# Attention scores from stacked high and low parts, with a new order of operations on every engine, in a decoder layer

**Profile.** How to read it: one execution, slowest core, us unless ns; L and a number is a source line. 1 busy time by engine, 2 the same in 40 slices (tenths; PEclk the granted TensorE clock), 3 DMA queues, 4 the chain that set the end, 5 groups by cost and what they waited for, 6 DMA issues and landing times. The chain is left out here.

```text
span 713.2 us, 19758 instructions
## 1 busy us (share of the span) xinstructions
PE 649.6 (91%) x5936; PEld 545.2 (76%) x5936; DVE 484.2 (68%) x2137; ACT 381.6 (53%) x993; POOL 332.7 (47%) x562
## 2 busy tenths in 40 slices
PE   5787999999999999999999999885499999999991
PEld 4565777877877877787788777553399999999991
DVE  3464668877877777877877786534077778777771
ACT  1243665765765765666666666543155454544530
POOL 2232344645546546556455455424105464554536
PEclk9999999999999999999999999955599999999996
DMA  5227536322322222232232232101247887868730
GB/s 139 74 67 213 169 83 183 85 69 69 78 72 71 68 80 73 57 89 64 61 94 64 59 90 56 37 16 28 69 131 237 241 245 236 284 212 264 228 115 19
DMA packets 83159, 81.81 MB, mean 115 GB/s; under 512 B 29406, under 2 KB 77331, under 8 KB 83118
## 3 DMA queue, kind: packets, MB, share of 16 engines
q1 hardware_dynamic: 79022, 75.49, 37.1%
q0 software_dynamic: 4096, 5.81, 2.8%
HBM read 62.31 MB, written 13.21 MB: 106 GB/s over the span
## 5 line engine op out<-in xcount | busy, mean ns | idle before, releaser
L1168 POOL TENSOR_TENSOR space<-space,mx 100x400 f32<-100x400 f32 x128 | 109.2, 854 | 185.3 <-DVE mx L981 183.5
L981 DVE CUSTOM_DVE_ANT_0 space<-bank,cst 100x100 f32<-100x100 f32 x512 | 102.5, 257 | 50.5 <-PE bank L673 32.3
L673 PE MATMUL bank<-kM,qh 128*100 128x400 f32 x256 | 100.5, 393 | 12.1 <-DMA kM<-khl 6.8
L726 PE MATMUL bank<-bxT,w 128*128 128x200 f32 x512 | 92.3, 340 | 2.1 <-ACT bxT L759 2.1
L726 PEld LDWEIGHTS bank<-bxT,w 128*128 128x128 f32 x512 | 89.0, 195 | 2.6 <-ACT bxT L759 2.6
L759 ACT ACTIVATE pT<-bank 100x400 f32<-100x400 f32 x128 | 63.3, 495 | 20.6 <-PE bank L650 20.5
L787 ACT ACTIVATE space<-space 100x400 f32<-100x400 f32 x128 | 68.3, 533 | 9.4 <-POOL space L1168 9.3
L748 PE MATMUL bank<-w2h,hh 128*100 128x256 f32 x256 | 72.9, 285 | 0.1
L748 PE MATMUL bank<-w2h,hl 128*100 128x256 f32 x256 | 71.8, 281 | 0.0
L748 PE MATMUL bank<-w2l,hh 128*100 128x256 f32 x256 | 71.7, 280 | 0.0
L650 PE MATMUL bank<-cst,space 100*100 100x100 f32 x512 | 69.4, 258 | 0.0
(11 more groups left out here) (135 smaller groups left out, 1635.1 us busy)
## 6 DMA issues: line engine op xcount, KB each, us to landing
w<-in_w SPq DMA_DIRECT2D x32, 1024.0 KB, 7.8
cT<-in_ctxT SPq DMA_DIRECT2D x32, 361.0 KB, 3.6
kM<-khl SPq DMA_DIRECT2D x256, 25.0 KB, 2.0
slots<-empty SPq DMA_DIRECT2D x1, 3250.0 KB, 12.4
space<-slots SPq DMA_DIRECT2D x16, 203.1 KB
early<-slots SPq DMA_DIRECT2D x16, 203.1 KB
xT<-in_xT SPq DMA_DIRECT2D x16, 200.0 KB, 2.6
xN<-in_x SPq DMA_DIRECT2D x32, 100.0 KB
```

The source lines that it names most:

```text
L673: i = mm(psS[g % 2][0:S, 0:HQ * S], q_[:, c, s * S:(s + 1) * S], kM[:, s, c, k_, h0:h0 + HQ, :], start=first, stop=end)
L726: i = mm(psH[q][:, (j % 2) * CAP:(j % 2 + 1) * CAP], w1[:, r, c, j * P:(j + 1) * P], bxT[:, r, c, :], start=c == 0, stop=c == DC - 1)
L981: i = dve.tensor_tensor_reduce(sc[:, h, :], psS[g % 2][0:S, j * S:(j + 1) * S], dec, 1.0, -3.0e38, ALU.mult, ALU.max, mx[:, h:h + 1])
L1168: pool.tensor_tensor(quad, quad, mx[:, g * HQ:(g + 1) * HQ].rearrange("p (h o) -> p h o", o=1).broadcast_to([S, HQ, S]), ALU.subtract).the ...
```

**Old kernel.**

- median of 3 runs: 716.44 us (710.55 to 716.48)
- profiled execution: 715.29 us, span 713.2 us
- TensorE (PE) busy: 649.6 us, 91%
- VectorE (DVE) busy: 484.2 us, 68%
- ScalarE (ACT) busy: 381.6 us, 53%
- GpSimd (POOL) busy: 332.7 us, 47%
- mean granted TensorE clock: 0.951
- scores' products, kM with qh: 256, the last begins at 443.1 us

**Reference program.**

```python
def attn(x, ...):                       # x: 32 x 100 x 256, H, HD = 16, 16
    q, k, v = x @ W_q, x @ W_k, x @ W_v
    latent_kv = (k + v) @ W_down_kv     # 64 wide
    k_rec, v_rec = latent_kv @ W_up_k, latent_kv @ W_up_v   # split over heads
    scores = jnp.einsum('bhqd,bhkd->bhqk', qh, k_rec) / math.sqrt(d)
    scores = scores * decay[None, None, :, :]
    attn = jax.nn.softmax(scores, axis=-1)
    return jnp.einsum('bhqk,bhkd->bhqd', attn, v_rec) @ W_o   # heads merged
...
x = _layernorm(x + attn(x, ...))
x = _layernorm(x + xattn(x, ctx_1024, ctx_1024, mask, ...))
x = _layernorm(x + ffn(x, ...))         # argmax expert, gate, capacity 200
```

**Modification.** The high and low parts of two heads now stand one above the other in 96 rows: per head the queries' (high, low, high) against the keys' (high, high, low), so one product gives the whole score of its heads. Two heads share a product: the keys stand in the diagonal blocks, 200 columns. A group of four heads takes two products of 200 columns rather than three of 400. To get there, high and low queries and keys are written to DRAM for a pair of batches (four DMAs of 102.4 KB for either), and read back into qS and kM per batch (two and four DMAs, 307.2 KB together for either). Keys are projected for two batches at once. Every engine's order is rewritten as one body per pair of batches, with stages up to 11 batches back; banks M0 to M2 are passed in as arguments. The tile pT has four buffers rather than two. Operations on VectorE, ScalarE and GpSimd otherwise are the same in kind and number, save that the keys are cast for a pair at once. The expert stage is untouched.

```diff
-        qh, ql = sb("qh", [P, DC, 2 * S], F32R), sb("ql", [P, DC, 2 * S], F32R)
+        qhl = sb("qhl", [P, 2, 2, DC, S], F32R)
+        khl = sb("khl", [P, 2, 2, DC, S], F32R)
         latS = sb("latS", [P, 2 * S], F32R)
-        khl = sb("khl", [P, DC, 2, S], F32R)
-        kh, kl = khl[:, :, 0, :], khl[:, :, 1, :]
-        kM = sb("kM", [P, 2, DC, 2, HP, S], F32R)
+        kM = sb("kM", [KR, 2, 2, HQ, DC, S], F32R)
+        qS = sb("qS", [KR, 2, HQ, DC, S], F32R)
         vS = sb("vS", [S, 2, H, STRIP])
...
+        keys_d = nc.dram_tensor("keys_d", [2, 2, STRIP, HQ, DC * S], F32, kind="Internal").ap()
+        queries_d = nc.dram_tensor("queries_d", [2, 2, STRIP, HQ, DC * S], F32, kind="Internal").ap()
...
-        def turns(eng, step):
-            for u in range(LOOP0):
-                for s in range(2):
-                    step(Step(u, s))
-            with eng.Fori(LOOP0, LOOP1) as u:
-                for s in range(2):
-                    step(Step(u, s))
-            for u in range(LOOP1, STEPS):
-                for s in range(2):
-                    step(Step(u, s))
+        def turns(eng, body, depth):
+            for u in range(depth + 1):
+                body(u)
+            with eng.Fori(depth + 1, B // 2) as u:
+                body(u)
+            for u in range(B // 2, B // 2 + depth):
+                body(u)
...
+            def write_keys(p):
+                if not p.live:
+                    return
+                ready(sp, (d_kl, p), (l_kM[0], p.back(1), 64), (l_kM[1], p.back(1), 64))
+                for g in range(HQ):
+                    sp.dma_start(keys_d[:, :, :, g, :].rearrange("t s r f -> r (t s) f"),
+                                 khl[g * STRIP:(g + 1) * STRIP].rearrange("r t s c q -> r (t s) (c q)").bitcast(F32)).then_inc(o_k, 16)
+            def write_queries(p):
+                if not p.live:
+                    return
+                ready(sp, (d_ql, p), (l_qS[0], p.back(1), 32), (l_qS[1], p.back(1), 32))
+                for g in range(HQ):
+                    sp.dma_start(queries_d[:, :, :, g, :].rearrange("t s r f -> r (t s) f"),
+                                 qhl[g * STRIP:(g + 1) * STRIP].rearrange("r t s c q -> r (t s) (c q)").bitcast(F32)).then_inc(o_q, 16)
+            def place_keys(b):
+                if not b.live:
+                    return
+                if b.first:
+                    sp.wait_ge(p_zero, 1)
+                    sp.wait_ge(d_zero, 1)
+                ready(sp, (o_k, b.pair().n(64)), (s_S, b.back(2), Q))
+                for j in range(2):
+                    high, low = (keys_d[t, b.par, j * HD:(j + 1) * HD, :, :].rearrange("d g f -> d (g f)") for t in range(2))
+                    to = kM[:, b.par, j, :, :, :].rearrange("r g c q -> r (g c q)").bitcast(F32)
+                    sp.dma_start(to[j * 2 * HD:(j + 1) * 2 * HD, :],
+                                 high.rearrange("d (o f) -> d o f", o=1).broadcast_to([HD, 2, HQ * DC * S])).then_inc(l_kM[b.par], 16)
+                    sp.dma_start(to[4 * HD + j * HD:4 * HD + (j + 1) * HD, :], low).then_inc(l_kM[b.par], 16)
+            def place_queries(b):
+                if not b.live:
+                    return
+                ready(sp, (o_q, b.pair().n(64)), (s_S, b.back(2), Q))
+                to = qS[:, b.par, :, :, :].rearrange("r g c q -> r (g c q)").bitcast(F32)
+                rows = queries_d[:, b.par, :, :, :].rearrange("t r g f -> r t (g f)")
+                sp.dma_start(to[0:4 * HD, :], rows).then_inc(l_qS[b.par], 16)
+                sp.dma_start(to[4 * HD:6 * HD, :], rows[:, 0, :]).then_inc(l_qS[b.par], 16)
...
-            def lay_out_keys(st, k):
-                waits(sp, (d_kl, st.at(1, k, 1)), *[(s_S, st.at(Q, k + 2, Q))] * st.live(k + 2))
-                for h in range(HP):
-                    rows = slice(h * HD, (h + 1) * HD)
-                    sp.dma_start(kM[rows, st.par(k), :, :, h, :].bitcast(F32), khl[rows, :, :, :].bitcast(F32)).then_inc(l_k[h // HQ], 16)
...
+                store(b(-11))
+                write_queries(p(-1))
+                if not isinstance(u, int) or 2 * u + (-4) >= 2:
+                    load_xN(b(-4))
+                if not isinstance(u, int) or 2 * u + (-5) >= 2:
+                    load_cT(b(-5))
+                store(b(-10))
+                if not isinstance(u, int) or 2 * u + (-4) >= 2:
+                    load_cT(b(-4))
+                if not isinstance(u, int) or u + (0) >= 1:
+                    load_xT(p(0))
+                write_keys(p(-1))
+                place_queries(b(-2))
+                place_keys(b(-2))
+                place_queries(b(-1))
+                place_keys(b(-1))
+                if not isinstance(u, int) or 2 * u + (-3) >= 2:
+                    load_xN(b(-3))
+            turns(sp, body, 6)
...
+            def free(*users):
+                for s_, of in users:
+                    if of.live:
+                        pe.wait_ge(s_, of.n())
                         return
...
+            def keys(p, pb, *users):
+                if not p.live:
+                    return
+                if p.first:
+                    pe.wait_ge(d_wu, 5)
+                ready(pe, (d_lat, p))
+                free(*users)
                 for o in range(DC):
                     for k in range(2):
-                        i = mm(M0[:, o * S:(o + 1) * S], wukS[:, k, o * P:(o + 1) * P], latS[:, half_ * S:(half_ + 1) * S],
+                        i = mm(pb[:, o * 2 * S:(o + 1) * 2 * S], wukS[:, k, o * P:(o + 1) * P], latS[:, :],
                                start=k == 0, stop=k == 1)
                 i.then_inc(s_k, 1)
-            def context_values(st, *bank_free):
-                waits(pe, *bank_free)
...
+            def scores(b, g):
+                if not b.live:
+                    return
+                if g == 0:
+                    ready(pe, (l_kM[b.par], b.half(64)), (l_qS[b.par], b.half(32)))
+                if g >= 2:
+                    ready(pe, (d_max, b, Q, g - 1))
+                else:
+                    ready(pe, (d_max, b.back(1), Q, g + 3))
+                c = g // 2
+                for k in range(2):
+                    at = 2 * (g % 2) + k
+                    i = mm(psS[g % 2][0:S, k * 2 * S:(k + 1) * 2 * S], qS[:, b.par, at, c, :], kM[:, b.par, :, at, c, :], start=True, stop=True)
+                i.then_inc(s_S, 1)
...
-                        c, h0 = g // 2, HQ * (g % 2)
-                        for q_, k_, first, end in ((qh, 0, True, False), (ql, 0, False, False), (qh, 1, False, True)):
-                            i = mm(psS[g % 2][0:S, 0:HQ * S], q_[:, c, s * S:(s + 1) * S], kM[:, s, c, k_, h0:h0 + HQ, :],
-                                   start=first, stop=end)
-                        i.then_inc(s_S, 1)
...
+            def body(u):
+                b, p = functools.partial(Batch, u), functools.partial(Pair, u)
+                turn_x2(b(-10), M1, (e_x1T, b(-7)), (d_pose, p(-6)))
+                cross_query(b(-7), M0, (d_ql, p(-1)), (d_z2, b(-9)))
+                out_proj(b(-6), M2, (e_o, b(-8)), (e_v, b(-4)))
+                logits(b(-10), M1, (e_x2T, b(-10)))
+                context_values(b(-7), M0, (e_qh, b(-7)))
+                turn(b(-5), 2)
+                scores(b(-4), 0)
+                scores(b(-4), 1)
+                cross_scores(b(-7), M1, (d_lg, b(-10)), (e_x1T, b(-7)))
+                context(b(-6), M0, (e_vh, b(-7)), (d_ql, p(-1)))
+                cross_out(b(-8), M2, (d_z1, b(-6)), (e_o, b(-8)))
+                turn(b(-5), 3)
+                latent(p(-1), M1, (d_B, b(-7)), (d_lat, p(-2)))
+                values(b(-3), M2, (d_z2, b(-8)), (d_z1, b(-6)), (e_v, b(-4)))
+                context_values(b(-6), M0, (e_kv, b(-6)))
+                scores(b(-4), 2)
+                scores(b(-4), 3)
+                turn(b(-4), 0)
+                turn_x2(b(-9), M1, (d_lat, p(-1)), (d_B, b(-7)), (d_lg, b(-10)))
+                keys(p(-1), M0, (e_vh, b(-6)), (d_ql, p(-1)))
+                weigh(b(-5), 0)
+                weigh(b(-5), 1)
+                weigh(b(-5), 2)
+                weigh(b(-5), 3)
+                turn_x1(b(-6), M0, (d_kl, p(-1)), (e_vh, b(-6)))
+                turn_cross(b(-7), M1, (e_x2T, b(-9)), (d_lat, p(-1)))
+                turn(b(-4), 1)
+                scores(b(-3), 0)
+                logits(b(-9), M2, (e_v, b(-3)), (d_z2, b(-8)), (d_lg, b(-11)))
+                cross_query(b(-6), M0, (e_x1T, b(-6)))
+                weigh_cross(b(-7), M1, (e_BT, b(-7)))
+                scores(b(-3), 1)
+                turn(b(-4), 2)
+                cross_scores(b(-6), M2, (d_lg, b(-9)), (e_v, b(-3)))
+                out_proj(b(-5), M0, (e_qh, b(-6)))
+                context(b(-5), M1, (e_o, b(-7)), (d_lat, p(-1)))
+                cross_out(b(-7), M0, (d_z1, b(-5)), (e_vh, b(-7)))
+                scores(b(-3), 2)
+                turn(b(-4), 3)
+                scores(b(-3), 3)
```

(202 more changed lines are left out.)

863 lines of the change are left out of this document (411 added, 452 removed).

**Forecast.** The prediction took TensorE to set the pace in the attention stage, with VectorE almost as tight. From 716.4 us it took 52 for faster batches and added 5 for fill and drain: 669 us; predicted 668 us, range 638 to 702.

**After the run.** Run time went down by 11.4%.

The changed kernel takes 633.05 us (median of 4 runs, 631.71 to 635.07) against 715.84 us: ratio 0.886, 95% interval 0.881 to 0.891. That is faster by 11.4%; 668 us was predicted. Its profiled execution has a span of 633.3 us.

What follows compares the result with a forecast made beforehand.

Steps and rivals of the forecast that it cites:

- counted only as a risk: All stages: new order and DRAM trip put waits into every pair, period stays 13.6 us, 726 us; slower: 0.07.
- TensorE sets the pace, since it is busy 99.67 us in 100: Attention stage: TensorE is the limiting engine, busy 99.67 us in 100 against VectorE's 78.08 us.
- 12 products of 387 and 346 ns, 4.48 us per batch, down to 8 at 280 ns, 2.24 us: Score products on TensorE: 4.48 us per batch falls to 2.24 us, taking 280 ns per new product.
- not 0.5: Key products on TensorE: 8 of 100 columns per pair become 4 of 200, about 0.5 us less per batch.
- The forecast removed 2.7 us: TensorE, scores and keys together: 2.7 us less per batch, so TensorE would need 10.9 us.
- The period of 11.8 us, a gain of 1.8: Attention stage at full pace: one batch takes 11.8 us, 1.8 us less than 13.61 us.
- two nearly full engines, VectorE at 10.6 us of work per batch: Attention stage: VectorE, at 10.6 us per batch, is almost as tight as TensorE at 10.9 us.
- neither reaches its floor: Attention stage: two nearly full engines in fixed order don't both reach their floor, so 11.8 us per batch is expected.
- About 29 batches at the full pace: Attention stage: 1.8 us less per batch over about 29 batches gives 52 us.
- the fill and the drain cost 5 us more: Fill and drain: a second DMA trip and a deeper drain are charged 5 us.
- The way through DRAM stays hidden in mid stage: Attention stage: about 2 MB per pair to DRAM and back stays hidden, with DMA at 0.28 and copies issued early.

**Why the prediction was wrong.**

It forecast faster, from 716 to 668 us; the kernel took 633.05 us, so the direction was right and the size was not. The gain was put down to the wrong part of the change, and two errors partly cancelled: more work was counted as removed than was, and the gain of the new order was put at nothing.

**The main cause of the result is the new order of operations, which the prediction counted only as a risk.** The changed kernel with the old amount of work put back (three score products of 400 columns per group, keys projected and cast per batch), so that only the order, the buffers it needs, the trip through DRAM and the stacked form (products with 96 rows for 128) were new, took 669.45 us where the old kernel took 714.34 us: 45 of some 82 us. The score work alone, put into the old order, gave 14 us (700.63 us, where the old kernel took 714.71). Of the remaining 23 us, the keys' smaller work is 7 in the new order (669.45 to 662.32 us; in the old order it was not tried), and some 15 exist only when order and smaller score products are both there: in the new order these products are worth 662.3 - 633.1 = 29 us.

**"TensorE sets the pace, since it is busy 99.67 us in 100" is the step that failed.** When each batch lost some 1.5 us of score products in the old order, the period (the time from one batch to the next) went only from 13.61 to 13.29 us. With the old work in the new order TensorE shows 100.00 us busy in 100, and the period is 12.55 us, 1 us shorter (at most 0.25 us of that by the stacked form, as a product of 400 columns covers 0.244 us there and 0.265 us before). So a full row wasn't a full engine. The row of the weight loads shows it: idle 21.8 us in 100 before, which is 2.97 us per batch; 12.8 us with only the order changed, 1.6 us per batch. A product that is still recorded as running can cover such a stop. That the loads stop for data that isn't there is a reading, shown only in part: ahead of the weighings of values, where the loads stood idle longest in the old order (18.7 us in 300), the profile names ScalarE's copy for 3.1 us and nothing for the rest. These are the kernel before's windows, beside those with the order alone:

```profile
core 0: us, PE busy (x) PEld busy (x) DVE busy (x) ACT busy (x) POOL busy (x), PEclk, DMA share, GB/s
...
100.00:200.00 100.00, 99.69 (x1066) 79.05 (x1066) 76.50 (x421) 66.52 (x195) 51.99 (x100) 1.00 0.35 92
```

```profile
100.00:200.00 100.00, 100.00 (x1142) 87.32 (x1141) 83.13 (x455) 70.49 (x208) 56.90 (x112) 1.00 0.49 136
```

The Trainium skill, page "TensorE: Matmul & The Clock Gate", section "Step-by-step: what each phase is for", says that TensorE pulls the next weight load ahead while the current product runs; these rows agree, as weight loads and products are busy at once for most of each 100 us.

**The work taken out was mis-sized.** The prediction multiplied counts by mean durations: 12 products of 387 and 346 ns, 4.48 us per batch, down to 8 at 280 ns, 2.24 us. Products overlap. Read from the time that all score products cover in a window, a batch had 3.18 us (23.09 us for 87 products) and has 1.52 us (12.94 us for 68): 1.66 us less, not 2.24. Within one order it is less still: 1.35 us in the new one (the 12 old products cover 2.87 us there) and 1.45 us in the old one (the 8 new ones cover 1.73 us). The keys gave 0.3 us (4.4 us for 28 products, four a batch; then 2.7 us for 16, two a batch), not 0.5. The forecast removed 2.7 us where at most 2.0 went. The Trainium skill, same page, section "Back-to-back issue gap", says that in a stream of pairs of weight load and product the spacing of the products is set by both together, and differs from the gap of one product alone. The trace shows the second half of that in kind: products of 200 columns last 291 ns each and cover 0.190 us each.

**The period of 11.8 us, a gain of 1.8, was 11.36 us, a gain of 2.25.** The argument, two nearly full engines, VectorE at 10.6 us of work per batch, named the right neighbourhood: VectorE rose from 78.08 to 94.71 us busy in 100. That neither reaches its floor held too. But VectorE isn't the one that sets the pace now: with its reciprocal halved, the time fell by 1.4 us only, where 0.6 us in each of 32 batches would be 20. TensorE's work did count in the new order as long as it was the old amount: 1.35 us less of score products took the period from 12.32 to 11.36 us. Taking another 1.0 us per batch from TensorE (one of two products left out in two projections) gave 5 us at best, in one run, as the clock fell in the others. So neither engine's work alone seems to set the pace now; which chain between engines does was not tried.

**"About 29 batches at the full pace" and "the fill and the drain cost 5 us more" missed another part.** The average over all 31 periods between reciprocals fell from 13.55 to 11.15 us: 74.3 us. Fill and drain together cost 6.2 us less, not 5 us more. The drain became 16.7 us shorter, though stages lie up to 11 batches back; it is 36.4 us also with the old work put back, and 49.9 us with the new score work in the old order, so this too comes from the order. In the drain before, GpSimd waited 20.7 us for VectorE's moments and VectorE 10.3 us for the logits, in that first line up to 6.5 us at once; after, the two waits are 4.2 and 4.3 us:

```profile
POOL ve L1145 <- DVE mv L902: 20.7, 7, 6.5
DVE lg L999 <- PE bank L576: 10.3, 5, 5.3
```

```profile
DVE lg L1170 <- PE bank L717: 4.3, 4, 1.5
POOL ve L1364 <- DVE mv L1064: 4.2, 3, 2.9
```

The fill did cost more, 10.5 us, with the first score product at 35.9 instead of 19.4 us. In the first 60 us TensorE waited longest for the second pair's tokens (xT), and 4.5 us for the keys from DRAM:

```profile
PE bank L551 <- DMA xT<-in_xT: 15.7, 2, 14.3
...
PE bank L591 <- DMA kM<-keys_d: 4.5, 2, 2.4
```

The tokens came late because their load was issued late, at 25.27 us. On SyncE's queue it stands behind the writes of the queries, and these behind a DMA of 3250 KB that clears the slots of the experts. That DMA took 14.3 us to land; the four issues behind it took 10.31 us, where the four of the next pair took 1.88 us:

```profile
14.33 0.47 SPq L445 DMA_DIRECT2D slots<-empty  x1
14.85 10.31 SPq L363 DMA_DIRECT2D queries_d<-qhl  x4
25.27 0.98 SPq L332 DMA_DIRECT2D xT<-in_xT  x1
...
40.00 1.88 SPq L363 DMA_DIRECT2D queries_d<-qhl  x4
```

The kernel before issued the same clearing at 51.0 us, behind its fill. So the longer fill need not be the price of the deeper pipeline; no run moved the clearing back.

**The way through DRAM stays hidden in mid stage**, as forecast: the share of the DMA engines doubled, 0.28 to 0.57, and none of the waits there names it.

**What in the order matters is settled only in part.** It is not one stop. With each weighing of values one group later in the old order, and four buffers for it, the idle time ahead of it fell from 18.7 to 6.3 us in 300 and the time stayed (718.35 us against 714.96): the loads stood idle ahead of other operations. With seven of eight weighings of the new order moved up, closer behind their turnings, nothing else changed, the time went to 743.69 us; these weighings came too early both for ScalarE's copies and for the bank that VectorE had still to read, and the granted clock fell to 0.93 too. Both runs fit an order that works as a whole, in which each operation stands far enough behind what it reads and what it overwrites on every engine at once; that is argued from them, not shown. How much of it the longer distances bring, and how much the new sequence on each engine, was not separated.

**What to carry to other kernels.**

A TensorE row at 99% doesn't prove that TensorE is the limit: look at the weight loads' row beside it, and cost products by the time that a tile's products cover in a window, not by count times mean. In a software pipeline over five engines, take the order for a lever of its own size: here it brought three times what the smaller products brought without it, and it decided how much of the freed time could be used. One small wait taken out of such an order can come back elsewhere, as it did here; try the distances for all engines together. Look also at what stands ahead of the first loads on the DMA queue, and count periods over whole turns of the loop: over 17 periods instead of 16, the old order with the smaller products seems to gain 0.47 us per batch rather than 0.32.

**What the runs showed of the hardware beyond that.**

With one of two products left out in two of TensorE's projections, TensorE was busy 91.75 us in 100 and its granted clock read 0.93 (mixed between its 1.2 and 2.4 GHz levels) in that stretch of the profiled execution, where the changed kernel, 97.37 us busy, kept 1.00. With the weighings moved up, it was 87.80 us busy at 0.93. The kernel with the products left out took 627.87 us in the run with a mean granted clock of 0.957, and 636.37 to 642.47 us in the three with 0.920 to 0.926. So less work for TensorE needn't be less time where gaps open in its row.

One short VectorE operation, the subtraction of the largest logit on 100x32, took 192 ns before and 1343 ns after. It comes with the new order: with the order alone changed it took 1217 ns (mean of 9, 100 to 330 us). No experiment was made on why. The lines before and after, 200 to 300 us:

```profile
L1055 DVE TENSOR_TENSOR ld<-lg,lmax 100x32 f32<-100x32 f32 x4 | 0.8, 192 | 0.1
```

```profile
L1178 DVE TENSOR_TENSOR ld<-lg,lmax 100x32 f32<-100x32 f32 x4 | 5.4, 1343 | 0.1
```
